# A graph network's gathering sweeps: where SyncE issues the load of slot numbers two batches on

### What does this kernel compute?

```python
def linear(h, row, col, dis):          # passes 0, 1 (by dst) and 3 (by src)
    msg = h[row] * (dis[row] * dis[col])[:, None]
    return segment_sum(msg, col, n)

def dot_attention(h, rows, cols):      # pass 2
    q, k, v = h[rows] @ Wq, h[cols] @ Wk, h[cols] @ Wv      # 4 heads of 16
    e = exp(clip(einsum('ehd,ehd->eh', q, k), -10, 10))
    return segment_sum(e / (segment_sum(e, rows)[rows] + 1e-8) * v, rows, n)

def gat(x, src, dst):                  # passes 4 and 5, with self loops
    h = x @ W
    e = leaky_relu((h @ a_src)[src] + (h @ a_dst)[dst], 0.2)
    w = exp(e - segment_max(e, dst)[dst])
    return segment_sum(w / (segment_sum(w, dst)[dst] + 1e-16) * h[src], dst, n) + b
```

### What does the change do?

In `batch(n, q, more)` of SyncE the wait for the batch's four one-hots (`g_hot`) and the load of the slot numbers of batch n + 2 stand at the head of the batch, ahead of the waits for its evictions and its two stores, and no longer behind them. Nothing else changes; the last two batches of a sweep load nothing (`more` is false), as before.

```diff
                 def batch(n, q, more):
+                    if more:
+                        sp.wait_ge(g_hot, n * BT + (p * NT + BT))
+                        load_bytes(spread_u8[q], d, n + 2, g_spread[q])
                     for h in range(2):
                         sp.wait_ge(evicted, n * BT + (p * NT + 2 * h + 2 + 4))
                         if p in LINEAR:
...
                         else:
                             sp.dma_start(msg_table[ROW][rows, :].rearrange("(t p) c -> p t c", p=P),
                                          rows_stage[:, 2 * h:2 * h + 2, :]).then_inc(stored[h], 16)
-                    if more:
-                        sp.wait_ge(g_hot, n * BT + (p * NT + BT))
-                        load_bytes(spread_u8[q], d, n + 2, g_spread[q])
```

### What does the profiler show before the change?

The page is one execution under the profiler, slowest core; times in us unless marked ns, Lnnn a source line. Parts: engine busy times, 40 slices in busy tenths (PEclk is TensorE's granted clock), DMA queues, the critical chain, the costliest instruction groups (busy, mean ns, idle before and its releaser), DMA issues.

```text
span 21042.7 us, 546139 instructions
## 1 busy us (share of the span) xinstructions
PE 12565.9 (60%) x198983; PEld 11232.5 (53%) x198983; DVE 14799.1 (70%) x29830; ACT 8464.8 (40%) x21262; POOL 5877.3 (28%) x5206
## 2 busy tenths in 40 slices
PE   0150314656566667788885556576666667666666
PEld 0130203455445567788885445576555557655555
DVE  9980936677767765677777677645888874588887
ACT  0000006710670045433335730255666655566666
POOL 0037870056006600144441037301222210021221
PEclk9575557788777788888887877776666667765666
DMA  0001006877787768755555777575333327633332
GB/s 7 4 2 7 6 3 236 300 230 223 269 298 220 215 229 297 275 185 191 185 186 206 281 247 219 181 247 195 118 118 114 117 101 246 219 117 114 118 117 101
DMA packets 1205764, 3548.19 MB, mean 169 GB/s; under 512 B 261172, under 2 KB 264276, under 8 KB 1149012
## 3 DMA queue, kind: packets, MB, share of 16 engines
q1 hardware_dynamic: 845268, 2226.47, 30.1%
q0 software_dynamic: 359424, 1307.38, 20.2%
HBM read 2219.78 MB, written 1313.53 MB: 168 GB/s over the span
## 4 chain that ended last, share of the span: by engine, by line
DVE 30%; DMA 17%; PE 17%; issue 14%; DVEq 11%; POOL 7%; SPq 1%; ACT 1%; ACTq 1%; POOLq 0%
DMA work<-slot_bytes_by_src 10%; DVE tabr L1619 8%; DMA work<-slot_bytes_by_dst 5%; PE psum L1121 5%; POOL auxr L600 4%; DVE work L1868 4%; PE psum L1003 4%; PE psum L1060 3%; POOL accr L592 3%; DVE tabr L1225 2%; DVEq L1227 2%; DVEq L1926 2%; PE psum L1021 2%; DMA tabr<-part_table,index 1%; PE psum L1089 1%
## 5 line engine op out<-in xcount | busy, mean ns | idle before, releaser
L618 POOL DMA_INDIRECT tabr<-part_table,index x1728 | 2211.4, 1280 | 4250.5 <-DVE index L1609 3807.1
L637 POOL DMA_INDIRECT tabr<-msg_table,index x1152 | 1113.6, 967 | 6419.5 <-DVE index L1609 3257.9
L987 PE MATMUL psum<-accr,work 128*128 128x192 bf16 x13824 | 1855.6, 298 | 1431.3 <-DVE work L1560 700.4
L1031 PE MATMUL psum<-tabr 128*128 128x64 bf16 x41472 | 1965.1, 216 | 1186.4 <-DMA tabr<-part_table,index 723.0
L1031 PEld LDWEIGHTS psum<-tabr 128*128 128x128 bf16 x41472 | 1749.2, 113 | 1402.6 <-DVE tabr L1619 852.0
L987 PEld LDWEIGHTS psum<-accr,work 128*128 128x128 bf16 x13824 | 1407.1, 116 | 1879.7 <-issue 1224.1
L840 ACT ACTIVATE tabr<-tabr 128x64 f32<-128x64 f32 x9216 | 2231.7, 334 | 19.8
L764 ACT ACTIVATE accr<-psum 128x1152 bf16<-128x1152 f32 x1728 | 1944.2, 1125 | 444.8 <-PE psum L987 252.7
L1121 PE MATMUL psum<-tabr 128*128 128x65 bf16 x27648 | 1429.7, 233 | 581.0 <-DVE tabr L1928 580.9
L1121 PEld LDWEIGHTS psum<-tabr 128*128 128x128 bf16 x27648 | 1399.7, 125 | 597.5 <-issue 596.3
L1003 PE MATMUL psum<-work,tabr 128*128 128x64 bf16 x27648 | 1390.1, 210 | 534.4 <-DVE tabr L1587 528.0
(11 more groups left out here) (340 smaller groups left out, 26218.5 us busy)
## 6 DMA issues: line engine op xcount, KB each, us to landing
part_table<-accr SPq DMA_DIRECT2D x864, 768.0 KB, 3.9
msg_table<-work SPq DMA_DIRECT2D x576, 544.0 KB, 3.3
work<-slot_bytes_by_src SPq DMA_DIRECT2D x576, 512.0 KB, 5.0
auxr<-slot_rows_by_dst SPq DMA_DIRECT2D x288, 1024.0 KB
work<-slot_bytes_by_dst SPq DMA_DIRECT2D x288, 512.0 KB, 5.6
msg_table<-accr SPq DMA_DIRECT2D x288, 512.0 KB, 2.9
msg_v_table<-accr SPq DMA_DIRECT2D x288, 512.0 KB, 4.5
work<-slot_rows_by_src SPq DMA_DIRECT2D x144, 1024.0 KB, 4.7
```

The source lines that it names most:

```text
L618: nc.gpsimd.indirect_dma_start(came_of(r, t), None, table_of, bass.IndirectOffsetOnAxis(ap=index[r][:, t:t + 1].bitcast(u32), axis=0))\
L987: last = mm(psum[:, 4 * (j % 2) + k // 2, k % 2 * PARTS:(k % 2 + 1) * PARTS], hot_t[j % 4][:, k, :], block3[j % 4][:, 0, :], start=True, s ...
L1031: last = mm(psum[:, j, 0:F], hot[j % 4][:, k, :], came[j][:, k, i * F:i * F + F], start=(k == 0 and i == 0), stop=(k == GS - 1 and i == 2))
```

### How fast was the old version?

| | before |
|---|---|
| time, median of 3 runs | 21042.74 us (21001.06 to 21342.11) |
| profiled execution: its time, its span | 21044.77 us, 21042.7 us |
| PE / DVE / ACT / POOL busy | 60% / 70% / 40% / 28% |
| chain that ended last: `work<-slot_bytes_by_src`, `work<-slot_bytes_by_dst` | 10%, 5% |
| 3400 to 4200 us (pass 0): loads of slot numbers issued, GB/s, share of the DMA engines | 114, 301, 84.7% |
| 7700 to 8600 us (pass 2): the same | 102, 298, 85.6% |
| 13700 to 14300 us (pass 4): the same | 90, 246, 71.5% |
| gathering sweeps of the linear passes, first to last one-hot of L1560 | three, within 3282.7 to 12365.2 us |

### Did it help?

Run time went up by 3.3%.

| | before | after |
|---|---|---|
| time, median of 5 | 21038.16 us (20986.47 to 21342.11) | 21718.44 us (21703.47 to 22053.52) |
| ratio after / before | | 1.0332, 95% interval 1.0317 to 1.0346 |
| linear sweeps, passes 0, 1, 3 (first to last matmul) | 1005.6, 1006.1, 1072.9 us | 1258.9, 1259.4, 1257.9 us |
| sweep of pass 2 | 1259.1 us | 1439.3 us |
| sweeps of passes 4, 5 | 956.0, 955.8 us | 857.1, 857.9 us |

The kernel is 3.3% slower. The three linear sweeps give 253 + 253 + 185 = +692 us, pass 2 gives +180 us, passes 4 and 5 give back 99 + 98 = 197 us: together +675 us of the 680 us between the medians.

The account below looks back on a forecast made before the run. Linear sweeps were taken as bound by the first store's landing, sweeps 4 and 5 by evictions following TensorE. +450 + 70 - 190 = +330 us gave 21,370 us, 8 in 10 between 21,080 and 21,600.

Parts of the forecast that it names:

- The loop: Linear sweeps: the load enters the queue directly ahead of the first store, 2.5 us plus about 0.2 us after a store landed.
- The size of the linear sweeps: Three linear sweeps: a batch takes 8.15 us against 7.1 on average, about +1.05 x 432 = +450 us.
- the landing of load and store together: Linear sweeps: load and store issued together take 0.56 + 4.9 = 5.45 us to land, as in the other order.
- Pass 2: Sweep 2: the last one-hot comes just before the first pair of stores, which lands later, +0.5 x 144 = +70 us.
- Passes 4 and 5: Sweeps 4 and 5: the load leaves a batch earlier, its 2.83 us wait goes, -0.65 x 288 = -190 us.
- the 6.0 us that were to remain of a batch: Sweeps 4 and 5: evictions following TensorE, 1.5 us apart, leave 6.0 us of a 6.65 us batch.
- The other side: Load overlaps store: linear loop near 7.15 us, sweep 2 stays, only sweeps 4 and 5 gain, 20,850 us; no separate chance given.

### Why the direction was right and the size wrong

**The main cause.** The kernel became 680 us slower because in the sweeps of passes 0 to 3 the load of slot numbers now goes into SyncE's queue directly ahead of the batch's first store, and the next batch's evictions wait for that store, since the staging buffer holds one batch. A linear batch was closed before by the load (landing, one-hot, copy, store, load: 6.9 us); now the store closes it: landing, 2.5 us of VectorE, then 6.1 to 6.3 us from the load's issue to the store's landing, 8.74 us. With the load behind the first store and ahead of the second the linear sweeps took 1011 to 1055 us instead of 1258, pass 2 1126 instead of 1439; with a second staging buffer, and the load still ahead of the stores, the linear sweeps took 1033 to 1042 us. With SyncE's wait moved and the load left behind the stores they took 995 to 1016 us, so it is not the wait. The granted TensorE clock fell from 0.79 to 0.72 in pass 0, but the loop has no TensorE in its chain once ScalarE's read of block numbers is out, and the sweep still takes 1263 us, so it is not the clock either.

**The loop, foreseen.** The forecast said that the load needs the batch's last one-hot, that VectorE makes it only after the copy of the second tile, and that so the load leaves just ahead of the first store. The trace shows just that order, and 2.52 us from the store's landing to the load's issue (4208.84 to 4211.36), where 2.5 + 0.2 us were forecast.

**The size of the linear sweeps, wrong.** Forecast: 8.15 us a batch, +450 us; measured 8.74 us, +692 us. The failed step is the landing of load and store together, 5.45 us. It was taken from the opposite order, a load issued 0.56 us behind a store, and carried over to this order without a reason. In this order it is 6.1 to 6.3 us: 4202.54 to 4208.84 and 4211.36 to 4217.45. With it the loop is 2.52 + 6.1 to 6.3 = 8.6 to 8.8 us. Two parts are visible. SyncE issues the store 0.7 to 0.9 us behind the load, not 0.56 us. And the landing is ragged: in the packet records of pass 0 the sixteen increments of a landing of the first store come within 0.4 us before the change and spread over 1.24 us after it, while the load's packets start over 2.8 us instead of 1.9 us. The store counts as landed with the last of its sixteen increments. How much each part adds, and why the landing spreads, no run separates.

The Trainium skill, in "DMA: Bandwidth & Descriptors", section "Queues, rings and completion order", says that each engine takes its descriptors in ring order and that the increment of a semaphore lands only after every earlier write of that engine. By that rule the increment of a store behind a load waits, on each engine, for the load's writes there; the trace agrees as far as it goes, with stores that land 5.2 us after their issue instead of 3.9, but it does not tell the engines apart.

**Pass 2, wrong in size.** Forecast +70 us, 0.5 us a batch; measured +180 us, 1.25 us a batch. The step that failed is again the landing of the stores behind the load, put at 0.5 us more a batch: the first store of a pair lands 2.0 us later than before (5.0 against 3.0 us), the second 1.4 us later (5.9 against 4.5 us). The chain of pass 2 put 27.5% on ScalarE's read of block numbers after the change, and 10.1% before; yet with that read left out of both kernels the change still costs 168 of the 180 us, and there the store's landing leads the chain: 62.6% of it after the change and 1.0% before. The read was in the chain and not the cause of the difference.

**Passes 4 and 5: the gain right, what limits them afterwards not.** Forecast -190 us, measured -197 us; with the load moved in these two sweeps alone the kernel took 0.9921 of the time of the kernel before. One-hots run four tiles ahead there, so the load leaves a whole batch earlier and has mostly landed when it is wanted: VectorE's wait for it fell from 343.6 to 60.6 us in 600 us. But the 6.0 us that were to remain of a batch were taken from evictions that follow TensorE at 1.5 us a tile. After the change ScalarE sits idle for 158.2 of 600 us, 1.6 us a batch, on nothing that a releaser explains, at its read of block numbers; without that read this idle time is gone and a batch takes 772 / 144 = 5.4 us. So the forecast met the measured 6.0 us in part by luck: its limit was not the one that the kernel has.

**The other side, a fall to 20,850 us,** asked for a load that overlaps the store, so that the store still lands 3.9 us after its issue. The stores landed after 5.2 us.

### What carries over to other kernels?

An earlier issue of a load is worth what it is earlier by in its queue, and costs what it puts ahead of: look at which transfer comes next in that queue and who waits for its landing. Ask of each sweep how far the producer runs ahead; where it runs a batch ahead (the passes with one-hots four tiles ahead, 4 and 5) the edit took 10% off the sweep, where it runs one or two tiles ahead of the eviction (passes 0 to 3) it put 14% to 25% on. Do not take the landing of two transfers from the other order: here a store behind a load landed 6.1 to 6.3 us after the first issue, a load behind a store after 5.45 us, and with a single staging buffer a landing is part of the period.

### What did the runs show of the hardware?

- ScalarE's read of eight block numbers from SBUF into registers took, on average, 2.9 us in the linear sweeps before and 4.8 us after, 5.0 and 5.5 us in pass 2. The first one of a sweep, which runs before any store is issued, took 1.75 to 1.78 us in all six sweeps of the kernel before. It does not simply follow how busy the queue is: the 2.9 us stand beside a queue at 84.7%, the 4.8 us beside one at 66.0%, and with the load between the stores it took 2.8 us in pass 2 beside 94.0%. With it out of the loop the sweeps of passes 4 and 5 fell from 857 to 772 us with the early load, but only from 956 to 941 us with the late one: the next limit, covered by the first. Why it takes longer with the load ahead of the stores was not settled.
- In pass 2 the queue worked at 85.6% of the time before and at 94.0% with the load between the stores, with 1126 us for the sweep: for pass 2 the best order measured was one that neither kernel has. In passes 0 and 1 it was the load behind both stores, at 994 to 998 us against 1054.
